# A macaron layer in split fp32r: one gelu per chunk on ScalarE, the high part copied by VectorE

**Profile.** One profiled execution on the slowest core, in us unless ns is written; L12 is line 12 of the kernel. 1 busy time (PEld: TensorE's weight loads), 2 busy tenths in 40 slices (PEclk: granted clock), 3 DMA queues, 4 the chain that ended last, 5 costly groups with the idle time before them and its releaser, 6 DMA issues.

```text
span 599.8 us, 6796 instructions
## 1 busy us (share of the span) xinstructions
PE 559.8 (93%) x2421; PEld 407.1 (68%) x2421; DVE 427.7 (71%) x608; ACT 358.7 (60%) x388; POOL 300.0 (50%) x209
## 2 busy tenths in 40 slices
PE   6699898899999998999899999999899999999992
PEld 5478676678887885654554555557778888877871
DVE  6876899776468669597686795675668655757657
ACT  2657676578677765534314433526767777777770
POOL 4549977894956225469222342200953332595231
PEclk8889999899999999999899998999999999999997
DMA  5151240130311100000000000002110211103111
GB/s 151 36 180 67 72 152 24 59 119 1 106 35 66 42 0 1 1 0 1 0 2 1 2 0 1 0 2 98 46 36 0 95 49 37 45 27 105 36 36 36
DMA packets 17253, 26.43 MB, mean 44 GB/s; under 512 B 1418, under 2 KB 11203, under 8 KB 17219
## 3 DMA queue, kind: packets, MB, share of 16 engines
q1 hardware_dynamic: 16448, 25.44, 13.3%
q10 hardware_dynamic: 770, 0.55, 0.4%
HBM read 24.81 MB, written 1.18 MB: 43 GB/s over the span
## 4 chain that ended last, share of the span: by engine, by line
PE 72%; DVE 15%; POOL 7%; issue 3%; ACT 1%; DMA 1%; DVEq 0%; SPq 0%; POOLq 0%; ACTq 0%
PE psA L568 10%; PE psA L569 9%; PE psA L570 9%; PE psB L568 8%; PE psB L570 8%; PE psB L569 8%; PE psC L757 5%; PE psC L776 4%; PE psB L728 4%; DVE hl L1037 4%; POOL tok L495 3%; DVE km L1143 2%; POOL rstd L1204 1%; DVE bst L925 1%; PE psC L737 1%
## 5 line engine op out<-in xcount | busy, mean ns | idle before, releaser
L1037 DVE TENSOR_TENSOR hl<-hid,hh 128x1024 fp32r<-128x1024 f32 x128 | 190.5, 1492 | 92.1 <-ACT hid L844 89.6
L843 ACT ACTIVATE hh<-psA,cols 128x1024 fp32r<-128x1024 f32 x127 | 141.9, 1117 | 123.9 <-PE psA L570 114.7
L844 ACT ACTIVATE hid<-psA,cols 128x1024 f32<-128x1024 f32 x127 | 140.6, 1107 | 0.0
L1317 POOL TENSOR_TENSOR acc<-acc,gated 128x1024 f32<-128x1024 f32 x27 | 85.5, 3167 | 108.3 <-DVE gated L1060 108.3
L568 PE MATMUL psB<-hh,Wh 128*128 128x512 f32 x256 | 105.0, 410 | 6.3 <-DVE hl L1037 5.1
L568 PE MATMUL psA<-xh,Wh 128*128 128x512 f32 x256 | 103.4, 404 | 2.0 <-POOL Wl L1279 1.6
L569 PE MATMUL psA<-xl,Wh 128*128 128x512 f32 x256 | 102.5, 400 | 0.0
L570 PE MATMUL psB<-hh,Wl 128*128 128x512 f32 x256 | 101.9, 398 | 0.0
L569 PE MATMUL psB<-hl,Wh 128*128 128x512 f32 x256 | 101.3, 396 | 0.0
L570 PE MATMUL psA<-xh,Wl 128*128 128x512 f32 x256 | 101.2, 395 | 0.0
L568 PEld LDWEIGHTS psB<-hh,Wh 128*128 128x128 f32 x256 | 48.6, 190 | 20.7 <-DVE hl L1037 8.8
(11 more groups left out here) (172 smaller groups left out, 775.5 us busy)
## 6 DMA issues: line engine op xcount, KB each, us to landing
pb<-gate_table SPq DMA_DIRECT2D x32, 512.0 KB, 3.9
stage<-in_L_ffn_w_dram SPq DMA_DIRECT2D x14, 256.0 KB, 3.3
stage<-in_L_ffn_w_dram ACTq DMA_DIRECT2D x2, 256.0 KB, 3.9
x<-in_L_attn_x_dram SPq DMA_DIRECT2D x2, 256.0 KB, 4.6
x<-in_L_attn_x_dram SPq DMA_DIRECT2D x1, 512.0 KB, 6.9
stage<-in_L_attn_wq_dram SPq DMA_DIRECT2D x2, 256.0 KB, 3.3
wo_sb<-in_L_attn_wo_dram SPq DMA_DIRECT2D x1, 512.0 KB, 4.9
stage<-in_L_attn_wk_dram SPq DMA_DIRECT2D x2, 256.0 KB, 3.3
```

Source lines behind the costliest of these rows:

```text
L843: nc.scalar.activation(hh[:, slot(k), :], ps(st), ACT.Gelu, bias=bias)
L844: nc.scalar.activation(hid[:, k % 2, :], ps(st), ACT.Gelu, bias=bias).then_inc(hid_ready, 1)
L1037: nc.vector.tensor_tensor(hl[:, slot(k), cs], hid[:, k % 2, cs], hh[:, slot(k), cs].bitcast(F32), ALU.subtract).then_inc(hl_ready, 1)
L1317: nc.gpsimd.tensor_tensor(acc[:, b, :], acc[:, b, :], gated[:, g % 2, :], ALU.add).then_inc(acc_added, 1)
```

**Old kernel.**

| engine | busy us | share of the span |
|---|---|---|
| TensorE, matmul | 559.8 | 93% |
| VectorE | 427.7 | 71% |
| ScalarE | 358.7 | 60% |
| GpSimd | 300.0 | 50% |

**Reference program.**

```python
def _moe_forward(x, gate_w, gate_b, w1, b1, w2, b2, ln_g, ln_b):   # E = 8 experts, D = 128, F = 512
    logits = (x @ gate_w + gate_b) / TEMP
    topk_vals, topk_idx = jax.lax.top_k(logits, TOP_K)
    ...
    h = jnp.einsum('bsd,edf->bsef', x, w1) + b1
    h = jax.nn.gelu(h, approximate=False)
    expert_out = jnp.einsum('bsef,efd->bsed', h, w2) + b2
    out = jnp.einsum('bse,bsed->bsd', gate_probs, expert_out)
    ...
x = x + 0.5 * ffn(layernorm(x))
x = x + attention(layernorm(x))
x = x + 0.5 * ffn(layernorm(x))
```

**Patch.** ScalarE makes the gelu once, into hid in fp32. VectorE copies hid to hh, which rounds it to fp32r, waits for the copy, and then makes the same subtraction as before. ScalarE no longer waits for a free slot of hh; VectorE, which already waited for the same slot of hl, now writes both. The last chunk is done in halves in the same way.

```diff
@@ ScalarE, "up"
                     wait_full(act, st)
-                    if k >= HS:
-                        act.wait_ge(down_done, k - HS + 1)
                     if k >= 2:
                         act.wait_ge(hl_ready, k - 1)
                     bias = cols[:, s:s + 1]
                     if k < LAST_CHUNK:
-                        nc.scalar.activation(hh[:, slot(k), :], ps(st), ACT.Gelu, bias=bias)
                         nc.scalar.activation(hid[:, k % 2, :], ps(st), ACT.Gelu, bias=bias).then_inc(hid_ready, 1)
                     else:
                         for h in range(2):
                             cs = slice(h * BANK, (h + 1) * BANK)
-                            nc.scalar.activation(hh[:, slot(k), cs], ps(st)[:, cs], ACT.Gelu, bias=bias)
                             nc.scalar.activation(hid[:, k % 2, cs], ps(st)[:, cs], ACT.Gelu, bias=bias)\
                                 .then_inc(hid_ready if h else hid_half, 1)
@@ VectorE, "low"
                         cs = slice(0, BANK)
+                        link(nc.vector.tensor_copy(hh[:, slot(k), cs], hid[:, k % 2, cs]))
                         nc.vector.tensor_tensor(hl[:, slot(k), cs], hid[:, k % 2, cs], hh[:, slot(k), cs].bitcast(F32),
                                                 ALU.subtract).then_inc(hl_half, 1)
...
                     cs = slice(BANK if k == LAST_CHUNK else 0, 2 * BANK)
+                    link(nc.vector.tensor_copy(hh[:, slot(k), cs], hid[:, k % 2, cs]))
                     nc.vector.tensor_tensor(hl[:, slot(k), cs], hid[:, k % 2, cs], hh[:, slot(k), cs].bitcast(F32),
                                             ALU.subtract).then_inc(hl_ready, 1)
```

**Outcome.** Slower: a run takes 6.8% more time than it did.

The changed kernel takes 639.55 us (median of 4 runs, 637.78 to 642.27), beside 600.13 us for the kernel before on the same chip: a ratio of 1.0684, 95% interval 1.0631 to 1.0736. It is slower by 39 us; the span of the profiled execution grew from 599.8 to 636.0 us.

A forecast was written before the change was run, and what follows sets the result against it. VectorE would overrun in the first FFN at 60 to 120 us, with TensorE still the limit in the second: 12, 3 to 5, and 1 or 2 us lost, two or three regained, about +14, so 615 us, between 601 and 634.

The forecast's parts named there:

- The direction, and the first block: Slower, chance 0.77; first FFN, 60 to 120 us: 21 copies of 0.9 us make VectorE's 52.9 us 72, 12 too many.
- The size of the copy: 128x1024 copy on VectorE before hl: 0.7 to 0.8 us scaled from a 16x256 cast, 0.9 us with the added wait.
- The second FFN's 12.3 becomes 18.8, so it stays with TensorE and pays 1 or 2 us: Second FFN: VectorE's busy time per 20 us rises from 12.3 to 18.8, TensorE stays full, loss 1 or 2 us.
- neighbouring stretch: Stretches beside 60 to 120 us, VectorE busy 15 to 15.5 of 20: 6.5 more each, together 3 to 5 us lost.
- The stalls: VectorE beside GpSimd: hl averages 1498 ns over its undisturbed 1.23 us, so the copy is taken at 0.9 us.
- What came back: Gain set against the loss: two or three us from hid coming 1.1 us sooner and psA coming free sooner.
- The rival: Copy stays 0.7 us, VectorE catches up in gaps, shorter psA-to-hl path removes hl waits: about 597 us; faster given 0.10.

**Why the prediction was wrong.**

**The main cause of the outcome.** The copy of hid to hh, put on VectorE in front of each subtraction hl, made VectorE the limit of both FFNs, partly by its own time and partly by collisions with GpSimd. Undisturbed it takes 0.69 us, 128 x 0.69 = 88 us in all. Beside GpSimd's work VectorE's copies and subtractions stand longer: above their medians of 0.685 and 1.226 us each they lose 19 + 57 = 76 us in the changed kernel, against 34 us for the subtractions before. VectorE took 84.5 us of its added work into idle time, and the other 36 us are the loss in the profiled span. Of these, 18.4 fell in the first FFN's first block, 7.9 in its second and 14.4 in the second FFN, while the attention between them came 4.5 us shorter. That the cause is the copy's place on VectorE is shown by the run with one gelu in which ScalarE made the copy: 598.36 us, 0.9998 of the kernel before.

**The direction, and the first block.** The prediction said slower, by VectorE running over in the first FFN's first block, where it was 88% busy between 60 and 120 us. It gave that stretch 12 us, and 3 to 5 more to those beside it. VectorE is now 96% busy there (19.38, 19.59 and 18.90 us of 20). The end of hl of chunk 32, the block's last, moved from 126.2 to 144.6 us, 18.4 later. With GpSimd's adds of gated into acc left out of both kernels the change cost 19.4 us up to the end of the first FFN, and with them 26.3. The place was right and the size not far off, in part by luck: the 12 us rest on 21 chunks in those 60 us, at TensorE's pace of 2.8 us a chunk, and in the trace 18 subtractions hl start there, which by the same sum makes 9.

**The size of the copy.** The estimate of 0.7 to 0.8 us undisturbed, scaled from a cast of 16x256, was a little high (0.69), and 0.9 us with waits was near the mean of 0.83. That isn't where the prediction failed.

**The step that failed: "The second FFN's 12.3 becomes 18.8, so it stays with TensorE and pays 1 or 2 us".** The prediction added the copies to VectorE's busy 12.3 us of each 20 there and, as the sum stays under 20, left TensorE as the limit. The second FFN lost 14.4 us: from the start of the attention's last qm to the end the kernel took 219.2 us before and 233.6 after, at the same mean granted clock of 0.98. With GpSimd's adds left out of both kernels it lost 2.4 (218.0 and 220.4), about what the prediction allowed; so the missing term is the collisions with the adds. The first FFN's second block, of which the sum had at most the part in a neighbouring stretch, lost 7.9 us: 104.8 us from the end of hl of chunk 32 to the start of the attention's first R, against 96.9 before, and 98.2 in the changed kernel without the adds. The busy sum was nearly right, 36.97 us in the 40 between 480 and 520. What the share hid is one event for nearly each expert. The copy sits between VectorE's gated and hl. GpSimd's add, released by gated, begins while the copy runs, and the hl behind it stands for 3.31 us instead of 1.23, as if it did its work only when the add is over. VectorE's plain work for an expert of four chunks is 4 x (0.69 + 1.23) + 1.41 = 9.1 us, well under TensorE's 11.1; with 2.1 us of stall, and waits of 0.57 us for ScalarE and 0.48 for TensorE, the expert takes 12.08. Before the change hl came directly behind gated, ran first, and the add did most of the waiting. Without the adds the changed kernel's last block runs at TensorE's pace: 88.8 us, with TensorE busy throughout, against 95.7 with them. Over the whole kernel the change costs 39 us with the adds and 23 without.

**The stalls were sized from the old order.** The prediction allowed for GpSimd by scaling the copy with the old mean of hl, and left hl itself at 1498 ns. But the mean of hl rose by 177 ns, from 1492 to 1669 over all 128, 23 us in sum. In a run of the changed kernel whose adds were held back until the next hl was done, the time was still 634.03 us, and the stall fell on the hl after that. In that trace, around 530 us, the longest gap between VectorE's copies and subtractions is the 1.5 us in which it makes gated, and the add stands for 2.73 us.

**The copy collides too.** With both gelus kept, the copy cost 55 us (653.98 us), and in its place a one-input maximum of the same length cost 33 us (631.46 us); the maximum's mean of 678 ns shows no stall. The Trainium skill, page "SBUF — State Buffer", section "Who interferes with whom", states that VectorE's reductions never contend for the port pair shared with GpSimd, while copies in the two-port mode do. The traces agree: the copies beside both gelus lost 17 us above 0.685 us each, and the maxima none.

**What came back was more than allowed.** The prediction set two or three us against the loss for hid coming sooner. With the copy in place, dropping the second gelu was worth some 13 to 14 us (653.98 against 639.55 us), and VectorE, now the limit, waits for ScalarE less: 15.4 us against 35.0. With the copy on ScalarE the single gelu gained nothing (598.36 us).

**The rival.** The forecast's way to the other side, a shorter path from psA to hl that removes the hl waits for about 597 us, didn't come: TensorE's waits for hl grew from 5.1 to 32.5 us.

**What stays open.** The attention's 4.5 us go with a granted clock of 0.97 in its stretch before and 1.00 after; one profiled execution of each kernel can't tell whether that is chance. Without the adds that stretch took 151.9 us in the kernel before and 152.0 with the change. How the first block's loss divides between plain time and collisions wasn't tried by itself in the changed kernel. The adds have little part in it: without them hl of chunk 32 ended at 118.9 us in the kernel before and 136.6 with the change, 17.7 apart, and GpSimd's other work, such as the weight splits, was there in every run. Beside two gelus, hl of chunk 32 ended at 146.8 us with the copy and 9.7 us sooner with the maximum, where it ended at 126.2 before; so there about half of the block's loss would be the copy's collisions.

**What to carry to other kernels.**

A busy sum that stays under the limiting engine's isn't enough when two engines exclude each other: lay out one period in order of time, and look at what will stand next to what. An operation put between a signal and the work behind it changes which engine gets there first; here that turned a 0.54 us delay into one of 2.1 us in each period. To put the order back isn't enough where the gaps are shorter than the other engine's instruction: with the add held back, the delay fell on the next subtraction (634.03 us). Where a copy has to be made, an engine with time left whose copies aren't stretched is the better place: here ScalarE, at 1.05 us in the mean and 1.06 at most instead of 0.69.

**What was not expected.**

The fp32 to fp32r copy of 128x1024 takes 0.69 us on VectorE alone, but up to 2.89 us beside GpSimd, and a maximum over single elements of half that size, 0.68 us, is never stretched. GpSimd's adds cost even the kernel before 12 to 13 us (586.42 us without them, 598.98 with them on the same chip), although GpSimd was busy for only half of the span.
